# A two-layer graph kernel: own values transposed into a PSUM tile of their own, slot one-hots built a step earlier, sums and the sort's last turn reordered, scatters paced

**Trace summary.** One profiled execution on the slowest core, in us unless ns is written; L12 is line 12 of the kernel. 1 busy time (PEld: TensorE's weight loads), 2 busy tenths in 40 slices (PEclk: granted clock), 3 DMA queues, 4 the chain that ended last, 5 costly groups with the idle time before them and its releaser, 6 DMA issues. The chain is left out here.

```text
span 3612.5 us, 83559 instructions
## 1 busy us (share of the span) xinstructions
PE 3176.3 (88%) x20978; PEld 2594.4 (72%) x20978; DVE 2913.3 (81%) x7964; ACT 2662.8 (74%) x7851; POOL 1958.0 (54%) x1649
## 2 busy tenths in 40 slices
PE   0399999699998359999999999966999999999998
PEld 0244444477776148888888888855999999999998
DVE  7788888677773448888888888866999999999996
ACT  0288888599999247777777777734888888888887
POOL 0244444155550367777777777725555555555552
PEclk6699999899999669999999999987999999999999
DMA  1255555488888258888888888846666666666663
GB/s 33 71 199 201 200 199 200 150 301 310 307 309 319 98 196 310 309 309 309 309 308 309 309 311 310 308 155 204 231 235 235 232 233 235 236 235 236 233 232 112
DMA packets 335120, 861.23 MB, mean 238 GB/s; under 512 B 97962, under 2 KB 152401, under 8 KB 322506
## 3 DMA queue, kind: packets, MB, share of 16 engines
q1 hardware_dynamic: 241082, 678.75, 52.7%
q0 software_dynamic: 65744, 78.93, 7.6%
q10 hardware_dynamic: 28224, 102.77, 7.0%
HBM read 521.95 MB, written 416.51 MB: 260 GB/s over the span
## 5 line engine op out<-in xcount | busy, mean ns | idle before, releaser
L2175 ACT ACTIVATE e_mine<-e_mine,e_attention 128x32 f32<-128x32 f32 x3136 | 684.8, 308 | 58.5 <-DVE e_attention L2313 58.2
L1698 PE MATMUL c_qkv_ps<-w_qkv_hi,c_ht_hi 128*128 128x256 f16 x2352 | 642.5, 273 | 0.0
L1698 PE MATMUL c_qkv_ps<-w_qkv_lo,c_ht_hi 128*128 128x256 f16 x2352 | 642.5, 273 | 0.0
L1698 PE MATMUL c_qkv_ps<-w_qkv_hi,c_ht_lo 128*128 128x256 f16 x2352 | 642.4, 273 | 0.0
L2130 POOL DMA_INDIRECT e_kv<-kv_table,e_near x392 | 420.7, 1073 | 127.8 <-issue 100.4
L1590 POOL DMA_INDIRECT c_got<-y_table,c_near x392 | 394.9, 1007 | 110.0 <-issue 94.5
L2122 POOL TENSOR_TENSOR e_kv<-e_kv,e_part_of 128x1024 f32<-128x1024 f32 x98 | 188.4, 1923 | 411.7 <-DVE e_part_of L2336 411.7
L2190 PE MATMUL e_out_ps<-w_out,e_mean_t 128*128 128x256 f32 x1568 | 392.9, 380 | 0.0
L835 PE MATMUL a_h_ps<-a_ht,w_t 128*128 128x512 f32 x784 | 361.5, 604 | 29.7 <-ACT h L783 29.4
L1098 PE MATMUL mix_ps<-w_mix,hb 128*128 128x256 f32 x1568 | 357.8, 382 | 29.2 <-ACT hb L1067 29.2
L765 POOL DMA_INDIRECT dst_slots<-dst_word,dst_goal x240 | 233.5, 973 | 267.6 <-ACT a_hn L801 195.6
(11 more groups left out here) (423 smaller groups left out, 8112.2 us busy)
## 6 DMA issues: line engine op xcount, KB each, us to landing
kv_table<-c_kv SPq DMA_DIRECT2D x98, 1024.0 KB, 6.7
h_table<-h ACTq DMA_DIRECT2D x98, 512.0 KB, 2.6
h<-h_table SPq DMA_DIRECT2D x98, 512.0 KB
y_table<-y_out ACTq DMA_DIRECT2D x98, 512.0 KB
agg_table<-agg_out SPq DMA_DIRECT2D x98, 512.0 KB
c_agg<-agg_table SPq DMA_DIRECT2D x98, 512.0 KB, 4.6
x_table<-c_x SPq DMA_DIRECT2D x98, 512.0 KB
q_table<-c_q SPq DMA_DIRECT2D x98, 512.0 KB, 4.3
```

What stands on the lines that cost most here:

```text
L1698: last = nc.tensor.matmul(qkv_ps[n][:, j * D:(j + 1) * D], h[u][:, kc, j * P:(j + 1) * P], wt[:, kc, n * D:(n + 1) * D], start=m == 0, sto ...
L2175: last = nc.scalar.activation(of_head, of_head, ACT.Copy, scale=attention[u][:, j, h, 0:1])
```

**Starting point.**

| What | Value |
|---|---|
| median of the runs | 3615.07 us |
| the profiled execution: its own time, its span | 3614.24 us, 3612.5 us |
| busy over the span: TensorE, VectorE, ScalarE, GpSimd | 88%, 81%, 74%, 54% |
| stage a, 300 to 400 us: TensorE, VectorE, ScalarE busy | 94.2, 84.3, 86.3 us |
| stage a and the start of b, 150 to 850 us: a_h product waits for ScalarE's `h`; ScalarE's `h` waits for the product | 29.4 us in 94 waits; 33.4 us in 93 |
| stage c, 1400 to 2300 us: VectorE's waits | 78.7 us for ScalarE's c_ht_hi, 29.5 us for ScalarE's c_std, 2.7 us for itself, none for TensorE |
| stage c, 1400 to 2300 us: TensorE's waits | 34.1 us for VectorE's c_agg, in 81 waits |
| stage e, 3000 to 3200 us: TensorE, VectorE, ScalarE, GpSimd busy | 200.0, 182.5, 169.5, 110.1 us |
| granted TensorE clock in the four rows above | 1.00 |

**Computes.**

```python
h = relu(layernorm(x))
# layer 1: h @ w1.T + b1, batch norm over all nodes, relu, @ w2.T + b2, @ w_gcn.T; then
msgs = xw[src] * (dinv[src] * dinv[dst])[:, None]
x = x + segment_sum(msgs, dst) + b_gcn
h = relu(layernorm(x))
# layer 2: attention over the edges, 8 heads of 32, softmax grouped by row = src
s = einsum('edh,edh->eh', q[row], k[col])
a = exp(s - segment_max(s, row)[row]) / z[row]
x = x + segment_sum(a[:, None, :] * v[col], row).reshape(n, -1) @ Wo + bo
```

**Change tried.** Stage a: ScalarE's evacuation and TensorE's product act one tile later, and the scatters of a pair of tiles wait for both tiles. Stage b: the sort's last turn stands ahead of the last tiles on TensorE and VectorE, with most of the overflow test behind it; GpSimd's scatters follow a turn later, the last 16 by the last tiles. Stage c: the second half sums stand behind the third projection. Stage e: the own values are no longer accumulated by an identity product into the mean's two PSUM tiles; they are transposed into `own_ps`, and VectorE adds them to what ScalarE has copied from the one `mean_ps`. The one-hots of the slots are built by four TENSOR_SCALARs with an f32 operand, one step ahead, instead of one TENSOR_TENSOR.

```diff
-        slot_lane = sb("slot_lane", [P, NT * ROWS], F16)
+        slot_lane = sb("slot_lane", [P, NT * ROWS])
...
# stage a, GpSimd
-                        if k % per_pair == 0 and k > 0:
-                            pool.wait_ge(hn_ready[0], k // per_pair)
+                        pair, c = divmod(k, per_pair)
+                        if c == 0 and pair > 0:
+                            pool.wait_ge(hn_ready[0], pair)
+                        if c == per_tile:
+                            pool.wait_ge(hn_ready[1], pair + 1)
# stage a: ScalarE h1 store at(4) -> at(5), h1 evacuation at(3) -> at(4), ht at(1) -> at(2);
#          TensorE product at(2) -> at(3); VectorE bn_stats at(4) -> at(5)
...
# stage b, TensorE
                     body(0, True)
                     with pe.Fori(1, beside) as b:
                         body(b, True)
-                    with pe.Fori(beside, plan.bodies) as b:
-                        body(b, False)
-                    for t in range(plan.bodies * BODY, NT):
-                        mix_tile(t // 2, t % 2)
                     with pe.Fori(0, after) as s:
                         for m in range(TAKEN):
                             sort_column(s + beside, m)
...
+                    with pe.Fori(beside, plan.bodies) as b:
+                        body(b, False)
+                    for t in range(plan.bodies * BODY, NT):
+                        mix_tile(t // 2, t % 2)
                     pe.wait_ge(over_ready, 1)
# stage b, VectorE: the same, with the overflow test ahead of the last three tiles
...
# stage b, GpSimd
+                    def a_turn_later(i, m):
+                        hold(pool, hot_ready_s, i * TAKEN + (TAKEN + m + 1))
+                    def by_the_last_tiles(i, m):
+                        turn, u = divmod(NT - TAKEN // 2 - 3 + m // 2, 2)
+                        pool.wait_ge(y_ready[u], turn + 1)
...
# stage c, TensorE
                         project(at(7), 1)
+                    if at(7) is not None:
+                        project(at(7), 2)
                     if at(3) is not None:
                         sums(at(3), 1)
-                    if at(7) is not None:
-                        project(at(7), 2)
...
# stage e, ScalarE
-                            nc.scalar.activation(mean_t[u][:, kc, :], mean_ps[kc][:, :], ACT.Copy).then_inc(mean_t_ready, 1)
+                            nc.scalar.activation(mean_t[u][:, kc, :], mean_ps[:, :], ACT.Copy).then_inc(mean_copied, 1)
# stage e, TensorE
-                    wait_past(pe, mean_t_ready, t * 2 + (kc - 1))
+                    wait_past(pe, mean_t_ready, t * 2 + kc)
                     for j in range(ROWS):
-                        nc.tensor.matmul(mean_ps[kc][:, j * P:(j + 1) * P], kv[w][:, j, D + kc * P:D + (kc + 1) * P], hot[w][:, j, :],
-                                         start=True, stop=False)
-                        last = nc.tensor.matmul(mean_ps[kc][:, j * P:(j + 1) * P], mine[w][:, j, kc * P:(kc + 1) * P],
-                                                ident[:, :], start=False, stop=True)
+                        nc.tensor.matmul(mean_ps[:, j * P:(j + 1) * P], kv[w][:, j, D + kc * P:D + (kc + 1) * P], hot[w][:, j, :],
+                                         start=True, stop=True)
+                    for j in range(ROWS):
+                        last = nc.tensor.transpose(own_ps[:, j * P:(j + 1) * P], mine[w][:, j, kc * P:(kc + 1) * P], ident[:, :])
# stage e, VectorE
+                def add_own(at, kc):
+                    t, u = ring_tile(at), at[1] % 2
+                    dve.wait_ge(mean_copied, t * 2 + (kc + 1))
+                    v.tensor_tensor(mean_t[u][:, kc, :], own_ps[:, :], mean_t[u][:, kc, :], ALU.add).then_inc(mean_t_ready, 1)
...
-                    if at(0) is not None:          # first in the step
-                        v.tensor_tensor(hot_h[s][:, :, :], lane[:, 0:P].unsqueeze(1).to_broadcast([P, ROWS, P]),
-                                        slot_lane[:, bass.ds(t * ROWS, ROWS)].unsqueeze(2).to_broadcast([P, ROWS, P]),
-                                        ALU.is_equal).then_inc(hot_h_ready, 1)
...
+                    if at(-1) is not None:         # behind the attention of at(2)
+                        for j in range(ROWS):
+                            last = v.tensor_scalar(hot_h[s][:, j, :], lane[:, 0:P], slot_lane[:, bass.ds(t * ROWS + j, 1)], None, ALU.is_equal)
+                        last.then_inc(hot_h_ready, 1)
+                    if at(3) is not None:
+                        add_own(at(3), 0)
...
+                    if at(3) is not None:
+                        add_own(at(3), 1)
                     if at(4) is not None:
                         result(at(4), 1)
```

More of the change, by code:

```diff
@@ L772, in step @@
                     def step(at):
+                        if at(5) is not None:
+                            i, u = at(5)
+                            act.wait_ge(h1_ready[u], i + 1)
+                            act.dma_start(h1_table[bass.ds((i * 2 + u) * P, P), :], h1[u][:, :, :].rearrange("p k c -> p (k c)")).then_inc(h1_stored[u], 16)
                         if at(4) is not None:
                             i, u = at(4)
[L775 to L778, removed]
                             act.wait_ge(product_ready[u], i + 1)
@@ L785, in step @@
                             last.then_inc(h1_ready[u], 1)
-                        if at(1) is not None:
-                            i, u = at(1)
+                        if at(2) is not None:
+                            i, u = at(2)
                             act.wait_ge(turned[u], i + 1)
@@ L803, in step @@
                             last.then_inc(hn_ready[u], 1)
-                    over_tiles(act, plan, 4, step)
+                    over_tiles(act, plan, 5, step)
                     for u in two:
@@ L828, in step @@
                             last.then_inc(turned[u], 1)
-                        if at(2) is not None:
-                            i, u = at(2)
+                        if at(3) is not None:
+                            i, u = at(3)
                             pe.wait_ge(ht_ready[u], i + 1)
@@ L853, in _ @@
                     pe.wait_ge(all_taken, 2)
-                    over_tiles(pe, plan, 2, step)
+                    over_tiles(pe, plan, 3, step)
                 @block.vector
@@ L882, in step @@
                                        std_ready[u], rstd_ready[u], shift_ready[u], i)
-                        if at(4) is not None:
-                            i, u = at(4)
+                        if at(5) is not None:
+                            i, u = at(5)
                             t2 = i * 2 + u
@@ L923, in _ @@
                     v.tensor_scalar(n_self[:, :], turn_ps[1][:, 0:NT * ROWS], uneven[:, 0:1], even[:, 0:1], ALU.mult, ALU.add).then_inc(all_taken, 1)
-                    over_tiles(dve, plan, 4, step)
+                    over_tiles(dve, plan, 5, step)
                     for u in two:
@@ L1240, in _ @@
                         body(b, True)
[L1241 to L1244, removed]
                     with dve.Fori(0, after) as s:
@@ L1257, in chain @@
                         dve.wait_ge(tables, done[0])
+                    with dve.Fori(beside, plan.bodies) as b:
+                        body(b, False)
                     dve.wait_ge(totals_ready, 2)
-                    v.tensor_copy(upto[:, :], prefix[0][:, 0:subtiles]).then_inc(tables, 1)
-                    done[0] += 1
                     hold(dve, placed, takes * TAKEN + 1)
-                    dve.wait_ge(tables, done[0])
+                    v.tensor_copy(both[:, 1:2], dst_over[:, :])
+                    v.reduce_max(over[:, 1:2], degree[:, 0:subtiles], axis=AX.X)
+                    chain(v.tensor_copy(upto[:, :], prefix[0][:, 0:subtiles]))
                     chain(v.tensor_tensor(upto[:, :], prefix[1][:, 0:subtiles], upto[:, :], ALU.add))
-                    v.reduce_max(over[:, 0:1], upto[:, :], axis=AX.X)
-                    chain(v.reduce_max(over[:, 1:2], degree[:, 0:subtiles], axis=AX.X))
+                    chain(v.reduce_max(over[:, 0:1], upto[:, :], axis=AX.X))
                     v.tensor_scalar(over[:, 0:1], over[:, 0:1], float(P), None, ALU.is_gt)
                     chain(v.tensor_scalar(over[:, 1:2], over[:, 1:2], float(LAYERS), None, ALU.is_gt))
-                    v.tensor_copy(both[:, 1:2], dst_over[:, :])
                     v.tensor_tensor(both[:, 0:1], over[:, 0:1], over[:, 1:2], ALU.max).then_inc(over_ready, 1)
+                    for t in range(plan.bodies * BODY - 1, NT):
+                        mix_tile(t // 2, t % 2)
                     dve.wait_ge(over_summed, 1)
@@ L1298, in _, with put_by_src @@
                     beside, after, takes = load_takes(pool)
-                    def put_by_src(i, h, beside):
+                    def put_by_src(i, h, wait):
                         hold(pool, src_goals_ready, i * 2 + (h + 1))
@@ L1308, in put_by_src @@
```

(32 more changed lines are left out.)

**Outcome.** About level: a run takes 0.43% less time than it did.

The changed kernel takes 3596.23 us (median of 8 runs, 3594.22 to 3598.47), the kernel before 3610.78 us on the same chips (median of 8, among them the three whose median is 3615.07): a ratio of 0.9957, 95% interval [0.9947, 0.9968], 14.6 us faster. That is above the range of the prediction, 3535 to 3588 us.

What follows compares the result with a forecast made beforehand. The prediction took VectorE's list to bound stage e at about 10.97 us a tile. Stage e's 44 us plus stage b's 15 minus stage a's 2 made 57 us: 3558 us, 8 times in 10 between 3535 and 3588.

Steps and rivals of the forecast that it cites:

- stage e saves 0.45 us a tile, 44 us: Stage e: a tile falls from about 11.4 us to about 10.97, 0.45 us a tile, 44 us over 98 tiles.
- VectorE's list become the bound at 10.97: Stage e: VectorE's work per tile, 10.9 us plus 0.05, outlasts TensorE's 10.5 us and sets the tile time.
- four one-hots of 0.16 us replace an instruction that costs 1.80 us: Stage e, VectorE: four one-hots at the pace of 0.16 us cost 0.65 us a tile instead of 1.80.
- TensorE sets the pace of stage e before, with VectorE close behind it: Stage e before: TensorE never idles in tiles of about 11.4 us; VectorE waits once a tile, 0.51 us.
- Stage b, 15 us forecast: End of stage b: GpSimd scatters alone from about 1223 to 1238 us; hiding these scatters gains 15 us.
- Stage c, nothing forecast: Stage c: VectorE's loop runs through ScalarE, TensorE's 0.42 us wait for c_agg only moves; no gain.
- Stage a, 2 us lost by forecast: Stage a: the extra lag gains nothing and one more step of filling costs about 2 us.
- that ring: Stage a: product, evacuation and next product wait for each other; the extra lag doesn't open this, so no gain.

**Why the prediction was wrong.**

The forecast was 3558 us, a gain of 57: 44 from stage e, 15 from stage b, nothing from stage c, 2 lost in stage a. The changed kernel took 3596 us and gained 14.6 (17.6 between the two profiled spans). The gain comes from stage b, where scatters are hidden behind tiles. With that part alone the kernel took 3589.2 us against 3608.9 before, 19.7 us less, by the medians already more than the whole change brought. The rest of the change gave nothing, because a new stall in VectorE's loop of stage e, 22.6 us in all, ate the 18.4 us that this stage had gained.

- **The step that failed: stage e saves 0.45 us a tile, 44 us.** The forecast let TensorE fall to 10.5 us a tile and VectorE's list become the bound at 10.97, from 11.4. It weighed the instructions on VectorE's list and not where its program lies. Two things were wrong in it.
 - *The stall at the jump back, 22.6 us in the spans, was missing from the sum.* VectorE's loop of six tiles now stalls 1.6 to 1.9 us at each jump back and 0.37 us some instructions later, with nothing that the profile shows to wait for, and the instruction queue carries 116 packets instead of 45. With 64 trivial instructions ahead of that loop and nothing else changed, stalls and packets vanished (46 packets), stage e fell from 1112.4 to 1089.8 us and the kernel took 3568.1 us, 28 us less (the other 6 us lie in stages that these instructions don't touch). The reverse holds too: 52 such instructions ahead of the loop of the kernel before brought the stalls into it and made it 46 us slower, 3654.9 us. That the place of the loop decides is shown; that the stall is a fetch of instructions is inferred from the packets. The Trainium skill, page Runtime: NRT & Kernel Launch, section Instruction fetch mechanics, says that most engines hold their program in blocks of 256 instructions, two at a time, and that a taken branch to a block which isn't there stalls. By that rule a loop that touches three blocks would pay in every turn. The traces agree in the stall behind each jump back and in the packets; they show no addresses.
 - *The gain itself was mis-sized, 18.4 us for 44.* A tile took 11.38 us before (I had put 11.4) and 11.16 in the mean without the stalls; the forecast was 10.97. The sum let VectorE's whole wait for TensorE's e_small_ps vanish, but 0.21 to 0.24 us of it stays in every tile: TensorE starts that product only when VectorE has made e_layered, and in the time of the reply, 1.1 us of product and what lies around it, VectorE has just the 1.2 us of an add and a result to do. That VectorE's list itself came out near the forecast, at 10.93 us, is luck: the wait before was 0.63 us in the mean and not the 0.51 of the one tile that was read, so the list was 10.75 us and grew by 0.18, not by 0.05.
- **That four one-hots of 0.16 us replace an instruction that costs 1.80 us** was right in its number and wrong in its reason. One TENSOR_TENSOR in the new place takes 0.69 us, and the kernel with it took 3567.1 us, the same as with four. The 1.80 us were 0.69 us of work and 1.11 us of being held up by GpSimd's product on the values, 1.92 us long: with the own-value part alone the one-hots started 0.8 us later in that product and took 0.98 us, ending 0.54 us behind it as before. The move out of its way is what saved the time; the split into four saved none and made the loop longer.
- **That TensorE sets the pace of stage e before, with VectorE close behind it,** held: only relief of both shortens a tile. With the own values transposed alone the kernel took 3614.4 us, with the one-hots moved alone 3610.6, against 3611.2, both without stalls at the jump back: TensorE's 0.9 us ended in waiting for the one-hots, VectorE's 1.1 us in waiting for TensorE.
- **Stage b, 15 us forecast,** was right in its mechanism, that the scatters at its end can be hidden, and came out at 19.5 us. VectorE's wait for the slot tables, which are loaded behind the last scatter, fell from 15.35 to 0.59 us, and these 14.8 us are the forecast's 15. Another 3.4 us are the overflow test (1214.0 to 1217.4 before), which now lies beside the last tiles. VectorE's table work behind it, 7.1 us, still comes after them. The forecast took the end of stage b for GpSimd working alone, with scatters of 1 us; but until 1226.2 us VectorE worked too, and one scatter took 7.60 us beside that table work where the others take 0.97. By an estimate from these two rows 6.6 of the 15 us were this hold and not scattering. The rows of the kernel before:

```profile
1218.70 7.60 POOL L1311 DMA_INDIRECT src_slots<-staged_word,staged_goal  x1 [0.30 <-issue]
1219.09 7.09 DVE L1284 TENSOR_SCALAR absent<-own_degree 128x392 bf16<-128x392 f32 x8
1241.53 0.57 DVE L1286 TENSOR_SCALAR slots_i<-slots 128x784 int32<-128x784 int32 x1 [15.35 <-DMA slots<-dst_slots]
```

And of the changed one, where no scatter by source takes more than 1.00 us:

```profile
1220.69 0.57 DVE L1287 TENSOR_SCALAR slots_i<-slots 128x784 int32<-128x784 int32 x1 [0.59 <-DMA slots<-dst_slots]
```

- **Stage c, nothing forecast,** held to 0.1 us. TensorE's wait moved: 34.1 us for c_agg in 81 waits became 37.6 us for c_ht_lo in 80, and the loop through VectorE and ScalarE kept its length.

```profile
PE c_sum_ps L1685 <- DVE c_agg L1750: 34.1, 81, 0.5
```

```profile
PE c_turn_ps L1682 <- DVE c_ht_lo L1751: 37.6, 80, 0.5
```

- **Stage a, 2 us lost by forecast,** gained 2.3 us. The first product comes 3.8 us later (160.8 for 157.0) and the last evacuation 2.2 us earlier (670.0 for 672.2). No run has this part alone, and 2 us is near what executions differ by. Still, the three profiles with the changed stage a reach the first mix_ps product at 692.0 to 693.7 us, and the five with the old one at 694.7 to 696.6. TensorE's wait for ScalarE's h, which the forecast left as it was, fell from 29.4 us in 94 waits to 21.5 in 51 (150 to 850 us); so the extra lag did open that ring a little.

**What to carry to other kernels.**

When a change adds instructions to a long loop, look in the profile after it for idle time marked issue that comes once a turn, and for more packets on the instruction queue; a few dozen cheap instructions ahead of the loop show in one run whether its place is the cause. Before an instruction is made cheaper, look at what the neighbouring engines do while it runs: here one-hots of 0.69 us had taken 1.80 beside GpSimd's product, and another place in VectorE's list was all they needed. Where two engines are within some 0.6 us of each other in a tile, as TensorE at 11.38 and VectorE at 10.75 here, relieve both or expect nothing, and keep the wait of a ring in the sum even when both ends get faster.

**What the runs showed of the hardware.**

- VectorE's jump back in a long loop cost nothing, 1.6 to 1.9 us plus 0.37, or 2.2 to 2.5 plus 2.2 to 3.0 us, by where the loop lay in its program, with about 70 packets more on the instruction queue in a whole execution in both bad places. Of the free places none was compared with another.
- A VectorE TENSOR_TENSOR on f16 tiles in SBUF took 0.69 us alone and 1.80 us when it started 0.66 us into GpSimd's 1.92 us TENSOR_TENSOR; it ended 0.54 us behind it, and so it did when it started 1.48 us into it (0.98 us long).
- The reverse was seen too: a GpSimd scatter of 0.97 us took 7.60 us beside 7.09 us of VectorE's TENSOR_SCALARs from f32 to bf16 in the kernel before, and 6.80 to 6.88 us in the three other profiles with the old order of stage b's end. In all four it ended 0.12 to 0.13 us behind them; in the four with the new order nothing was scattered then, and no such scatter took over 1.01 us. No run was made to separate this from other causes.
- An f32 transpose of 128x128 is one instruction on TensorE where the identity product is two: the own values of stage e took 1568 instructions before and 784 after. Eight transposes took 1.04 us in stage a, against 0.22 us for each pair of the product in stage e.
